# A decoder layer on one core: x and ctx transposed by VectorE from exchanged 32x32 blocks, not by TensorE

## The chip, the cores and the metric

The kernel runs on one core of a Trainium2 chip. A core has five engines with a queue each: TensorE (PE; its weight loads are listed apart as PEld), VectorE (DVE), ScalarE (ACT), GpSimd (POOL) and SyncE (SP, which here issues nearly all DMAs). They run side by side and meet only at semaphores. The metric is the device time of one execution in microseconds.

## The reference

One decoder layer with normalisation after each part, on x of 64 x 128 x 128 (batch, tokens, features) and ctx of 64 x 77 x 96, all fp32:

```
x = layernorm(x + attn(x))          # self attention, 16 heads of 8, in chunks of 16 tokens:
                                    # once over neighbours, once over every third token; both summed, then Wo
x = layernorm(x + cross(x, ctx))    # one head of 128 over 77 context tokens, softmax
x = layernorm(x + experts(x))       # 8 experts of 512: (silu(x Wg) * (x Wu)) Wd, all computed,
                                    # summed with weights router * gate, renormalised
```

Every matrix product over features needs its activations with the features on the partitions, that is transposed: xT (128 x tokens) for q, k and v, ctxT (96 x context tokens) for the cross attention's K and V.

## The kernel before

The batch is cut into 16 groups of four items (T = 4). The feed-forward of a group is 32 chunks (8 experts x 4): each has three gate matmuls, three up matmuls and three down matmuls of 512 columns on PE (`three`, L596; three each because the weights are split into a high and a low part, `wH` and `wL`). ACT makes the silu (L794) and the high part of the product (L781), DVE the product with up (L996), POOL the low part (L1099). The down matmuls of chunk n are issued three chunks later; the gate matmuls of chunk n wait for the product of chunk n-2.

The attention of group g is cut into named steps, and the table `AT` (L104) says for each engine at which chunk of group g-1's feed-forward and at which of three places in it (0 after gate, 1 after up, 2 after down) a step is issued. `walk` (L286) goes through the 32 chunks and issues both. Before the first feed-forward, `walk` runs attention of group 0 alone, together with 24 weight pieces (one a chunk: SP loads it four ahead, ACT casts it, L774, and POOL subtracts, L1086). After the last attention, the last feed-forward runs alone. So there is a start, fifteen periods with both, and an end.

The steps that matter here, in the order of a period:

- `xl` on SP (chunk 0, place 0; L339): when PE has transposed x and ctx of this group and POOL has added the bias to x, it loads x and ctx of the next group with the tokens on the partitions, `x_in` (L323) and `ctx_in` (L324), one DMA each.
- `xt` on PE (chunk 0, place 1; L454): four transposes of x (L460) and four of ctx (L462) into the two banks of a PSUM pair. On ACT (chunk 0, place 2) two copies bring them to SBUF, `xT` (L687) and `ctxT` (L690). On POOL `xb = x_in + bias_o` (L1030), which the first residual sum uses at chunk 16.
- `qk` and `vn` on PE (chunk 1, place 0; L470, L471, L501): the products for q, k and v.
- from these: POOL's masked copies of q (L1053, L1044), the scores (L441, chunks 3 and 7), a shuttle of V through DRAM on SP (chunks 1 to 7), softmax on DVE, ACT and POOL with DVE's block transpose of the weights (L908), weights times V (L532, chunks 11 to 16, 544 matmuls of 16 columns or fewer), then the rest: output product, cross attention, and at chunks 27 to 31 `x2t`, `rt` (the router's logits) and the split of the result into `x2H` and `x2L` (L765, L946) for the next period's feed-forward.

The PSUM results of the steps alternate between two pairs of banks in the order of the list `JOBS` (L79): each job takes the pair that the job before the last had, and the semaphore of a pair counts its jobs (`PAIR`, `DONE_AT`). The waits in the steps keep a job from writing a pair that is still being read.

Of the kernel before, what the change touches and what calls it, by code (L numbers as in the profile page):

```python
# [28 lines left out]
ACT = mybir.ActivationFunctionType  # L29
# [5 lines left out]
P = 128  # L35
# [4 lines left out]
BLK = 2 * CHUNK  # L40
PADT = 144
NLOC, NATR = 4, 5
NBLK = NLOC + NATR
T = 4
# [34 lines left out]
JOBS = ["xt", "qk", "vn", "sc_last", "sc0", "sc1", "av", "kv", "wo", "x1t", "qx", "sx", "pt", "ax", "x2t", "rt"]  # L79
# [9 lines left out]
def atrous_half(r):  # L89
# [49 lines left out]
def build_decoder(nc, x, ctx, cst, WqT, WkT, WvT, WoT, bq, bk, bv, bo, Wxq, Wxk, Wxv, bxq, bxk, bxv,  # L139
# [10 lines left out]
    PIECES = 3 * E  # L150
    assert L == P and D == P and F == 4 * P and NCH == 32 and G * T == B

    with ExitStack() as stack:
# [43 lines left out]
        x_in = sb("x_in", [P, T, P])  # L197
        xb = sb("xb", [P, T, P])
        ctx_in = sb("ctx_in", [LC, T, DC])
        xT = sb("xT", [P, T, PADT])  # L200
# [17 lines left out]
        ctxT = sb("ctxT", [DC, T * LC])  # L218
# [37 lines left out]
        x_loaded, ctx_loaded, out_stored = sem("x_loaded"), sem("ctx_loaded"), sem("out_stored")  # L256
        dve_setup, pe_bias, bias_ready, act_setup = sem("dve_setup"), sem("pe_bias"), sem("bias_ready"), sem("act_setup")
# [55 lines left out]
        def _(sp):  # L313
# [8 lines left out]
            def load(g):  # L322
                sp.dma_start(x_in[:, :, :], x[bass.ds(g * T, T)].rearrange("b t d -> t b d")).then_inc(x_loaded, 16)  # L323
                sp.dma_start(ctx_in[:, :, :], ctx[bass.ds(g * T, T)].rearrange("b t d -> t b d")).then_inc(ctx_loaded, 16)  # L324
# [11 lines left out]
            def run_att(g, first=False, last=False, before=None):  # L336
                def step(name, args):
                    if name == "xl" and not last:
                        sp.wait_ge(pair_done[PAIR["xt"]], done_at("xt", g))  # L339
                        sp.wait_ge(xb_ready, 2 * g + 1)  # L340
                        load(g + 1)
                    elif name == "vs":

# [66 lines left out]
            load(0)  # L410
            for n in range(4):
                load_piece(n)
# [14 lines left out]
        def _(pe):  # L427
# [9 lines left out]
            def run_att(g, first=False):  # L437
# [15 lines left out]
                def step(name, args):  # L453
                    if name == "xt":  # L454
                        pe.wait_ge(x_loaded, 16 * g + 16)
                        pe.wait_ge(ctx_loaded, 16 * g + 16)
                        pe.wait_ge(x2L_ready, g)
                        t = pair[PAIR["xt"]]
                        for b in range(T):
                            nc_pe.transpose(t[:, 0, b * P:(b + 1) * P], x_in[:, b, :], ident)  # L460
                        for b in range(T):
                            ins = nc_pe.transpose(t[0:DC, 1, b * LC:(b + 1) * LC], ctx_in[:, b, :],  # L462
                                                  ident[0:LC, 0:LC])
                        ins.then_inc(pair_done[PAIR["xt"]], 1)
                    elif name == "qk":
                        pe.wait_ge(xT_ready, g + 1)
                        pe.wait_ge(lg_ready, g)
                        t = pair[PAIR["qk"]]
                        src = xT[:, :, 0:P]
                        nc_pe.matmul(t[:, 0, :], wqT[:, :], src, start=True, stop=True)  # L470
                        nc_pe.matmul(t[:, 1, :], wkT[:, :], src, start=True, stop=True).then_inc(pair_done[PAIR["qk"]], 1)  # L471
                    elif name == "sc":
                        b, = args
                        pe.wait_ge(qbd_ready, T * g + b + 1)
                        if b == 0:
                            pe.wait_ge(vS_ready, g + 1)
                            pe.wait_ge(ctxT_ready, g + 1)
                        elif b == 2:
                            pe.wait_ge(s_ready, 3 * g + 1)
                            if g > 1:  # L480
                                pe.wait_ge(r3_ready, g - 1)
# [16 lines left out]
                    elif name == "vn":  # L498
                        t = pair[PAIR["vn"]]
                        for b in range(T):  # L500
                            ins = nc_pe.matmul(t[:, 0, b * P:(b + 1) * P], xT[:, b, 0:P],  # L501
                                               wvT[:, :],
                                               start=True, stop=True)
# [33 lines left out]
                    elif name == "kv":  # L537
# [3 lines left out]
                        nc_pe.matmul(t[:, 0, 0:T * LC], wxk[:, :], ctxT[:, :], start=True, stop=True)  # L541
                        for b in range(T):
                            ins = nc_pe.matmul(t[0:LC, 1, b * P:(b + 1) * P], ctxT[:, b * LC:(b + 1) * LC],
                                               wxv[:, :], start=True, stop=True)
# [8 lines left out]
                    elif name == "x1t":  # L553
                        pe.wait_ge(x1_ready, g + 1)
                        pe.wait_ge(kx_ready, g + 1)
                        pe.wait_ge(vx_ready, g + 1)
                        t = pair[PAIR["x1t"]]
                        transposes(t, x1, P).then_inc(pair_done[PAIR["x1t"]], 1)
                    elif name == "qx":
                        pe.wait_ge(x1T_ready, g + 1)  # L560
                        t = pair[PAIR["qx"]]
                        nc_pe.matmul(t[:, 0, :], wxq[:, :], x1T, start=True, stop=True).then_inc(pair_done[PAIR["qx"]], 1)  # L562
                    elif name == "sx":
                        pe.wait_ge(qx_ready, g + 1)
                        pe.wait_ge(kx_ready, g + 1)
                        t = pair[PAIR["sx"]]
                        for b in range(T):
                            ins = nc_pe.matmul(t[:, 0, b * LC:(b + 1) * LC], QxT[:, b, :], KxT[:, b, :],  # L568
                                               start=True, stop=True)
                        ins.then_inc(pair_done[PAIR["sx"]], 1)  # L570
                    elif name == "pt":
                        pe.wait_ge(ex_ready, g + 1)
                        t = pair[PAIR["pt"]]
                        transposes(t, Px, LC).then_inc(pair_done[PAIR["pt"]], 1)
                    elif name == "ax":
                        pe.wait_ge(pxT_ready, g + 1)
                        pe.wait_ge(vx_ready, g + 1)
                        t = pair[PAIR["ax"]]
                        for b in range(T):
                            ins = nc_pe.matmul(t[:, 0, b * P:(b + 1) * P], PxT[:, b, :], Vx[:, b, :],  # L580
                                               start=True, stop=True)
                        ins.then_inc(pair_done[PAIR["ax"]], 1)
                    elif name == "x2t":
                        pe.wait_ge(x2_ready, g + 1)
                        t = pair[PAIR["x2t"]]
                        transposes(t, x2[g % 2], P).then_inc(pair_done[PAIR["x2t"]], 1)
                    elif name == "rt":
                        pe.wait_ge(x2T_ready, g + 1)
                        t = pair[PAIR["rt"]]
                        for b in range(T):  # L590
                            ins = nc_pe.matmul(t[:, 0, b * 2 * E:(b + 1) * 2 * E], x2T[:, b * P:(b + 1) * P],
                                               wrg[:, :], start=True, stop=True)
                        ins.then_inc(pair_done[PAIR["rt"]], 1)
# [64 lines left out]
        def _(act):  # L658
# [15 lines left out]
            def run_att(g, first=False):  # L674
                def step(name, args):
# [6 lines left out]
                    elif name == "xt":  # L682
                        act.wait_ge(pair_done[PAIR["xt"]], done_at("xt", g))
                        if not first:
                            act.wait_ge(pair_done[PAIR["vn"]], done_at("vn", g - 1))
                        t = pair[PAIR["xt"]]
                        sc.copy(xT[:, :, 0:P], t[:, 0, :].rearrange("p (b t) -> p b t", b=T)).then_inc(xT_ready, 1)  # L687
                        if not first:
                            act.wait_ge(pair_done[PAIR["kv"]], done_at("kv", g - 1))
                        ins = sc.copy(ctxT[:, :], t[0:DC, 1, 0:T * LC])  # L690
                        ins.then_inc(ctxT_ready, 1)
# [125 lines left out]
        def _(dve):  # L817
# [11 lines left out]
            ve.memset(xT[:, :, P:PADT], 0.0)  # L829
# [25 lines left out]
            def run_att(g, first=False):  # L855
# [5 lines left out]
                def step(name, args):  # L861
                    if name == "qk":
# [75 lines left out]
                    elif name == "rt":  # L938
                        dve.wait_ge(pair_done[PAIR["rt"]], done_at("rt", g))
                        v = pair[PAIR["rt"]][:, 0, 0:T * 2 * E].rearrange("p (s e) -> p s e", e=E)  # L940
# [80 lines left out]
        def _(pool):  # L1021
# [3 lines left out]
            def run_att(g, first=False):  # L1025
                def step(name, args):
                    if name == "xt":
                        pool.wait_ge(x_loaded, 16 * g + 16)
                        pool.wait_ge(x2_ready, g)
                        po.tensor_tensor(xb[:, :, :], x_in[:, :, :],  # L1030
# [126 lines left out]
```

## Time and profile before

| | |
|---|---|
| median of three runs | 1582.34 us (1580.62 to 1582.35) |
| the profiled execution, own time | 1581.66 us |
| its span, first to last instruction | 1579.8 us |
| busy PE / DVE / ACT / POOL | 1501.6 / 863.8 / 981.1 / 1129.7 us |
| mean granted TensorE clock | 0.972 |

The own time holds 1.86 us around the span. Busy times are sums over the whole span; a period of attention beside feed-forward takes about 93 us, the start some 97 us. Line numbers (L460) are those of the code above.

### The profile page before, as it was taken

What the parts mean: (1) busy time and instruction counts of PE and PEld (TensorE: products, weight loads), DVE (VectorE), ACT (ScalarE), POOL (GpSimd) and SP (SyncE); (2) the same over time, 40 slices, a digit from 0 to 9 for tenths busy, and PEclk for the clock granted to TensorE, in tenths of its full rate; (3) what the DMA queues carried; (4) which work ended last, traced back from release to release, by engine and by line L of the source; (5) the groups of instructions that cost most, each with busy time, mean ns of one, the idle gap of its engine ahead of it and who ended that gap; (6) DMA issues with size and microseconds to landing.
All of it is one profiled execution on the core that took longest, in us unless ns stands there. A gap on an engine that the chain in (4) does not pass through costs nothing.

```text
span 1579.8 us, 42228 instructions
## 1 busy us (share of the span) xinstructions
PE 1501.6 (95%) x16902; PEld 1195.2 (76%) x16902; DVE 863.8 (55%) x1754; ACT 981.1 (62%) x1732; POOL 1129.7 (72%) x956
## 2 busy tenths in 40 slices
PE   4479999999999999999999999999999999999996
PEld 3357787878777787887877777777777877788775
DVE  3245564745557464565746556574555647456543
ACT  2345766666676666667656675765657566566753
POOL 4556786857678686776868677686867868576776
PEclk7579999999999999999999999999999999999998
DMA  4311121211112021120202112021211212111110
GB/s 107 108 48 30 37 49 34 58 29 49 43 28 57 28 60 33 46 47 26 59 28 56 37 43 50 21 64 29 52 35 37 48 35 57 29 42 42 28 40 21
DMA packets 145334, 69.93 MB, mean 44 GB/s; under 512 B 90866, under 2 KB 126708, under 8 KB 145140
## 3 DMA queue, kind: packets, MB, share of 16 engines
q1 hardware_dynamic: 143904, 66.80, 16.7%
q8 instruction: 135, 2.21, 0.6%
q10 hardware_dynamic: 1236, 0.44, 0.1%
q14 instruction: 59, 0.48, 0.1%
HBM read 55.35 MB, written 11.83 MB: 43 GB/s over the span
## 4 chain that ended last, share of the span: by engine, by line
PE 90%; ACT 4%; issue 3%; POOL 2%; DVE 1%; ACTq 0%; DMA 0%; POOLq 0%; DVEq 0%
PE ring L598 15%; PE ring L600 14%; PE ring L599 14%; PE y_ps L598 8%; PE y_ps L600 7%; PE y_ps L599 7%; PE pair L532 7%; PE pair L441 6%; PE pair L450 2%; ACT big L671 1%; PE pair L562 1%; PE pair L568 1%; PE pair L580 1%; PE pair L550 1%; PE pair L470 1%
## 5 line engine op out<-in xcount | busy, mean ns | idle before, releaser
L1099 POOL TENSOR_TENSOR hL<-sh,hH 128x512 fp32r<-128x512 f32 x512 | 658.0, 1290 | 278.9 <-ACT hH L781 275.8
L794 ACT ACTIVATE sh<-ring 128x512 f32<-128x512 f32 x512 | 305.9, 597 | 428.6 <-PE ring L600 427.8
L996 DVE TENSOR_TENSOR sh<-sh,ring 128x512 f32<-128x512 f32 x512 | 348.6, 681 | 332.4 <-PE ring L600 229.2
L598 PE MATMUL ring<-x2H,wH 128*128 128x512 f32 x1024 | 425.5, 416 | 4.7 <-DVE x2L L946 3.7
L600 PE MATMUL ring<-x2H,wL 128*128 128x512 f32 x1024 | 400.8, 391 | 0.7 <-issue 0.7
L599 PE MATMUL ring<-x2L,wH 128*128 128x512 f32 x1024 | 400.3, 391 | 0.0
L781 ACT CAST hH<-sh 128x512 fp32r<-128x512 f32 x512 | 313.8, 613 | 2.1 <-DVE sh L996 1.0
L598 PEld LDWEIGHTS ring<-x2H,wH 128*128 128x128 f32 x1024 | 192.8, 188 | 47.1 <-issue 7.4
L600 PEld LDWEIGHTS ring<-x2H,wL 128*128 128x128 f32 x1024 | 192.7, 188 | 43.7 <-issue 1.1
L599 PEld LDWEIGHTS ring<-x2L,wH 128*128 128x128 f32 x1024 | 193.3, 189 | 37.4 <-issue 4.4
L598 PE MATMUL y_ps<-hH,wH 128*128 128x512 f32 x512 | 216.1, 422 | 3.3 <-POOL hL L1099 2.1
L600 PE MATMUL y_ps<-hH,wL 128*128 128x512 f32 x512 | 200.3, 391 | 0.0
L599 PE MATMUL y_ps<-hL,wH 128*128 128x512 f32 x512 | 200.2, 391 | 0.0
L532 PEld LDWEIGHTS pair<-late,Vst 64*32 64x32 f32 x8704 | 104.3, 146 | 62.6 <-issue 62.6
L1095 POOL TENSOR_TENSOR ysum<-ysum,yexp 128x512 f32<-128x512 f32 x112 | 144.0, 1286 | 1.9 <-DVE yexp L975 1.9
L532 PE MATMUL pair<-late,Vst 64*32 64x16 f32 (+2 forms) x8704 | 116.4, 214 | 18.5 <-issue 18.1
L1044 POOL TENSOR_TENSOR qo<-qv,cs 128x1024 f32<-128x1024 f32 x64 | 120.5, 1894 | 0.0
L598 PEld LDWEIGHTS y_ps<-hH,wH 128*128 128x128 f32 x512 | 96.2, 188 | 27.8 <-issue 6.5
L600 PEld LDWEIGHTS y_ps<-hH,wL 128*128 128x128 f32 x512 | 96.1, 188 | 21.4
L441 PEld LDWEIGHTS pair<-late,qo 128*64 128x64 f32 x2304 | 89.7, 146 | 25.7 <-issue 16.2
L441 PE MATMUL pair<-late,qo 128*64 128x64 f32 x2304 | 99.4, 248 | 8.8 <-POOL qo L1053 4.6
L599 PEld LDWEIGHTS y_ps<-hL,wH 128*128 128x128 f32 x512 | 96.6, 189 | 14.0
(130 smaller groups left out, 1630.8 us busy)
## 6 DMA issues: line engine op xcount, KB each, us to landing
cwb<-cwd SPq DMA_DIRECT2D x128, 256.0 KB, 3.3
x_in<-in_x SPq DMA_DIRECT2D x16, 256.0 KB, 3.0
v_loc<-vS SPq DMA_DIRECT2D x64, 64.0 KB, 1.7
Vst<-v_loc SPq DMA_DIRECT2D x128, 32.0 KB, 1.9
out<-yo SPq DMA_DIRECT2D x16, 256.0 KB, 3.9
v_atr<-vS SPq DMA_DIRECT2D x48, 64.0 KB, 2.0
Vst<-v_loc SPq DMA_DIRECT2D x192, 8.0 KB, 1.8
Vst<-v_atr SPq DMA_DIRECT2D x128, 24.0 KB, 1.8
```

The source lines that it names most:

```text
L441: ins = nc_pe.matmul(bank[BLK * 2 * s:BLK * 2 * (s + 1)], q[s], keys(Kq[:, :, b, :], j, s), start=True, stop=True)
L450: ins = nc_pe.transpose(t[0:n_out, 0, b * k:(b + 1) * k], s, ident[0:k, 0:k])
L532: ins = nc_pe.matmul(t[BLK * x:BLK * (x + 1), bank, at:at + step_ * (k - 1) + 1:step_], Vcol[rows, b, j, x], Pt[rows, b, j, x // 2, x % 2, ...
L598: nc_pe.matmul(dst, wH[(slice(None), *w)][:, a:a + P], rh, start=start, stop=False)
L599: nc_pe.matmul(dst, wH[(slice(None), *w)][:, a:a + P], rl, start=False, stop=False)
L600: return nc_pe.matmul(dst, wL[(slice(None), *w)][:, a:a + P], rh, start=False, stop=stop)
L781: sc.copy(hH[:, n % 4, :], sh[:, n % 4, :]).then_inc(hH_ready, 1)
L794: sc.activation(sh[:, n % 4, :], ring[2 * (NCH * f + n) % 3][:, :], ACT.Silu).then_inc(silu_ready, 1)
L996: ve.tensor_tensor(sh[:, n % 4, :], sh[:, n % 4, :], ring[(2 * (NCH * f + n) + 1) % 3][:, :], ALU.mult)\
L1044: po.tensor_tensor(Qbd[:, b % 2], Qr[:, b, 0:SBLK].rearrange("p j (s k) -> p (j s) k", s=WIN) .unsqueeze(2).broadcast_to([P, n, QUAD, CHUNK]),
L1095: po.tensor_tensor(ysum[:, :, :], ysum[:, :, :], yexp[:, :, :], ALU.add).then_inc(sum_done, 1)
L1099: po.tensor_tensor(hL[:, n % 4, :], sh[:, n % 4, :], hH[:, n % 4, :].bitcast(F32), ALU.subtract)\
```

## The change

x is loaded twice: once as before, straight into `xb`, for the residual sum; and once, for xT, as 32x32 blocks whose places are exchanged (block (i, j) of an item goes to block (j, i)) while each block itself stays as it is. ctx is loaded in that way only, with its 77 tokens padded to 96 by zeros that are set once. DVE's block transpose turns every 32x32 block in place, and the result is xT and ctxT. PE's step `xt` and ACT's two copies go.

- SP: `xl` moves from chunk 0 to chunk 8 and issues 4 + 9 DMAs with runs of 128 bytes; it waits for this group's xT and ctxT. A new step `xb` at chunk 26 loads the rows; it waits for the second layer's statistics on DVE (step `ax`, chunk 23), after which `xb` is not read any more. At the start the same 13 + 1 DMAs stand ahead of the first four weight pieces.
- DVE: a new step `xt` at chunk 0, place 0, ahead of the product of chunk 0: two block transposes, 128x512 and 96x384.
- PE: `qk` waits for xT alone; `vn` takes over the waits for `x2L` and the logits. `kv` reads ctxT with a stride of 96 for 77.
- `JOBS` loses `xt` and `rt`, so the two PSUM pairs change their roles; `rt` writes into the second bank of `x2t`'s pair with a semaphore of its own.
- POOL adds the bias in place, `xb = xb + bias_o`, after the wait for the row load.

```diff
-JOBS = ["xt", "qk", "vn", "sc_last", "sc0", "sc1", "av", "kv", "wo", "x1t", "qx", "sx", "pt", "ax", "x2t", "rt"]
+JOBS = ["qk", "vn", "sc_last", "sc0", "sc1", "av", "kv", "wo", "x1t", "qx", "sx", "pt", "ax", "x2t"]
...
-    "PE": {("xt",): (0, 1), ("qk",): (1, 0), ...
+    "PE": {("qk",): (1, 0), ...
-    "ACT": {("xt",): (0, 2), ("qk",): (1, 0), ...
+    "ACT": {("qk",): (1, 0), ...
-    "DVE": {("qk",): (0, 1), ...
+    "DVE": {("xt",): (0, 0), ("qk",): (0, 1), ...
-    "SP": {("xl",): (0, 0), ("vs",): (1, 0), ... ("cs",): (28, 1)}}
+    "SP": {("xl",): (8, 0), ("vs",): (1, 0), ... ("cs",): (28, 1), ("xb",): (26, 0)}}
...
             def load(g):
-                sp.dma_start(x_in[:, :, :], x[bass.ds(g * T, T)].rearrange("b t d -> t b d")).then_inc(x_loaded, 16)
-                sp.dma_start(ctx_in[:, :, :], ctx[bass.ds(g * T, T)].rearrange("b t d -> t b d")).then_inc(ctx_loaded, 16)
+                for j in range(D // BLK):
+                    cut = slice(BLK * j, BLK * (j + 1))
+                    sp.dma_start(x_cut[cut, :, :].rearrange("p b (i d) -> p (b i) d", d=BLK),
+                                 x[bass.ds(g * T, T), :, cut].rearrange("b (i t) d -> t (b i) d", t=BLK))\
+                        .then_inc(x_loaded, 16)
+                if g == 0:
+                    sp.wait_ge(pad_zero, 1)
+                for j in range(DC // BLK):
+                    cut = slice(BLK * j, BLK * (j + 1))
+                    for i in range(LPAD // BLK):
+                        k = min(BLK, LC - BLK * i)
+                        sp.dma_start(ctx_cut[BLK * j:BLK * j + k, :, BLK * i:BLK * (i + 1)],
+                                     ctx[bass.ds(g * T, T), BLK * i:BLK * i + k, cut].rearrange("b t d -> t b d"))\
+                            .then_inc(ctx_loaded, 16)
+
+            def load_rows(g):
+                sp.dma_start(xb[:, :, :], x[bass.ds(g * T, T)].rearrange("b t d -> t b d")).then_inc(xb_loaded, 16)
...
                     if name == "xl" and not last:
-                        sp.wait_ge(pair_done[PAIR["xt"]], done_at("xt", g))
-                        sp.wait_ge(xb_ready, 2 * g + 1)
+                        sp.wait_ge(xT_ready, g + 1)
+                        sp.wait_ge(ctxT_ready, g + 1)
                         load(g + 1)
+                    elif name == "xb" and not last:
+                        sp.wait_ge(var_ready, 2 * g + 2)
+                        load_rows(g + 1)
...
-                    if name == "xt":
-                        pe.wait_ge(x_loaded, 16 * g + 16)
-                        pe.wait_ge(ctx_loaded, 16 * g + 16)
-                        pe.wait_ge(x2L_ready, g)
-                        t = pair[PAIR["xt"]]
-                        for b in range(T):
-                            nc_pe.transpose(t[:, 0, b * P:(b + 1) * P], x_in[:, b, :], ident)
-                        for b in range(T):
-                            ins = nc_pe.transpose(t[0:DC, 1, b * LC:(b + 1) * LC], ctx_in[:, b, :],
-                                                  ident[0:LC, 0:LC])
-                        ins.then_inc(pair_done[PAIR["xt"]], 1)
-                    elif name == "qk":
+                    if name == "qk":
                         pe.wait_ge(xT_ready, g + 1)
-                        pe.wait_ge(lg_ready, g)
...
                     elif name == "vn":
+                        pe.wait_ge(x2L_ready, g)
+                        pe.wait_ge(lg_ready, g)
...
-                        sc.copy(xT[:, :, 0:P], t[:, 0, :].rearrange("p (b t) -> p b t", b=T)).then_inc(xT_ready, 1)
...
-                        ins = sc.copy(ctxT[:, :], t[0:DC, 1, 0:T * LC])
-                        ins.then_inc(ctxT_ready, 1)
...
+                    if name == "xt":
+                        dve.wait_ge(x_loaded, 16 * X_DMAS * (g + 1))
+                        if not first:
+                            dve.wait_ge(pair_done[PAIR["vn"]], done_at("vn", g - 1))
+                        ve.transpose(xT[:, :, :].rearrange("p b t -> p (b t)"),
+                                     x_cut[:, :, :].rearrange("p b d -> p (b d)")).then_inc(xT_ready, 1)
+                        dve.wait_ge(ctx_loaded, 16 * CTX_DMAS * (g + 1))
+                        if not first:
+                            dve.wait_ge(pair_done[PAIR["kv"]], done_at("kv", g - 1))
+                        ve.transpose(ctxT[:, :, :].rearrange("p b t -> p (b t)"),
+                                     ctx_cut[:, :, :].rearrange("p b d -> p (b d)")).then_inc(ctxT_ready, 1)
...
-                        pool.wait_ge(x_loaded, 16 * g + 16)
-                        pool.wait_ge(x2_ready, g)
-                        po.tensor_tensor(xb[:, :, :], x_in[:, :, :],
+                        pool.wait_ge(xb_loaded, 16 * g + 16)
+                        po.tensor_tensor(xb[:, :, :], xb[:, :, :],
```

## Rows read from the trace of the kernel before

**Rows 1.** The page's busy times: busy us, share of the span, instructions

```profile
PE 1501.6 (95%) x16902; PEld 1195.2 (76%) x16902; DVE 863.8 (55%) x1754; ACT 981.1 (62%) x1732; POOL 1129.7 (72%) x956
```

**Rows 2.** The page's chain that ended last, by engine

```profile
PE 90%; ACT 4%; issue 3%; POOL 2%; DVE 1%; ACTq 0%; DMA 0%; POOLq 0%; DVEq 0%
```

**Rows 3.** Busy time of a stretch: length, PE, PEld, DVE, ACT, POOL, clock, DMA share, GB/s

```profile
1218.00:1311.00 93.00, 92.82 (x1058) 73.87 (x1057) 53.60 (x109) 60.99 (x108) 68.81 (x59) 1.00 0.17 43
```

**Rows 4.** Timeline of PE, chunks 0 to 2 of a period: start, duration, work

```profile
1309.42 0.39 PE L599 MATMUL ring<-x2L,wH 128*128 128x512 f32 x1
1309.65 0.39 PE L600 MATMUL ring<-x2H,wL 128*128 128x512 f32 x1
1309.88 0.60 PE L460 MATMUL pair<-cs,x_in 128*128 128x128 f32 x4
...
1310.86 0.40 PE L599 MATMUL y_ps<-hL,wH 128*128 128x512 f32 x1
...
1316.02 0.39 PE L598 MATMUL ring<-x2H,wH 128*128 128x512 f32 x1
```

**Rows 5.** The same view, chunk 0 of the first period

```profile
98.42 0.63 PE L599 MATMUL ring<-x2L,wH 128*128 128x512 f32 x1
98.85 0.63 PE L600 MATMUL ring<-x2H,wL 128*128 128x512 f32 x1
...
101.16 0.60 PE L599 MATMUL ring<-x2L,wH 128*128 128x512 f32 x1
```

**Rows 6.** Timeline of the start; in brackets: idle before it, and what ended that

```profile
9.43 0.15 DVE L836 TENSOR_SCALAR bv<-cols 128x1 f32<-128x1 f32 x1 [2.34 <-DMA yo<-in_bxv]
...
14.07 1.12 PE L460 MATMUL pair<-cs,x_in 128*128 128x128 f32 x4 [1.89 <-ACT bias_x L806]
...
16.38 2.08 PE L470 MATMUL pair<-xT,wqT 128*128 128x512 f32 x2 [0.68 <-ACT xT L687]
16.52 0.62 ACT L774 CAST wH<-sh 128x512 fp32r<-128x512 f32 x1
```

**Rows 7.** Timeline of DVE, the products of chunks 31 and 0

```profile
1308.09 0.68 DVE L996 TENSOR_TENSOR sh<-sh,ring 128x512 f32<-128x512 f32 x1
1310.15 0.69 DVE L996 TENSOR_TENSOR sh<-sh,ring 128x512 f32<-128x512 f32 x1 [1.38 <-PE ring L600]
```

**Rows 8.** Groups by line, DVE's transposes: count, busy us, mean ns, idle before

```profile
L908 DVE STREAM_TRANSPOSE late<-big 128x1152 f32<-128x1152 f32 x32 | 44.0, 1375 | 27.3 <-POOL big L1063 27.2
...
L964 DVE STREAM_TRANSPOSE cwT<-cw 128x32 f32<-128x32 f32 x16 | 3.4, 211 | 0.5
```

**Rows 9.** Timeline of POOL and DVE in the same period

```profile
1315.92 1.19 POOL L1053 TENSOR_TENSOR qo<-qv,cs 128x256 f32<-128x256 f32 x2 [1.25 <-ACT qv L705]
...
1338.78 3.91 POOL L1099 TENSOR_TENSOR hL<-sh,hH 128x512 fp32r<-128x512 f32 x3
...
1339.53 1.37 DVE L908 STREAM_TRANSPOSE late<-big 128x1152 f32<-128x1152 f32 x1
```

**Rows 10.** SP's DMA issues: two of its timeline, one by line (us to landing)

```profile
4.60 1.78 SPq L330 DMA_DIRECT2D sh<-in_w_gate  x4
...
1331.41 5.13 SPq L372 DMA_DIRECT2D Vst<-v_atr  x8
...
x_in<-in_x SPq DMA_DIRECT2D x16, 256.0 KB, 3.0
```

**Rows 11.** SP's DMA queue, 1332 to 1337 and 1313.5 to 1316.3: packets, MB, share

```profile
q1 hardware_dynamic: 1511, 0.18, 23.1%
...
q1 hardware_dynamic: 839, 0.38, 46.8%
```

**Rows 12.** PE's waits from 100 to 1480 us; the start's timeline

```profile
PE pair L532 <- issue: 3.2, 4, 1.1
...
49.92 1.76 PE L532 MATMUL pair<-late,Vst 64*32 64x16 f32 x127 [2.09 <-issue]
...
60.86 0.58 ACT L724 COPY qo<-pair 128x512 f32<-128x512 f32 x1 [7.30 <-PE pair L532]
```

More of the change, by code:

```diff
@@ L150, in build_decoder @@
     PIECES = 3 * E
+    LPAD = -(-LC // BLK) * BLK
+    X_DMAS, CTX_DMAS = D // BLK, DC // BLK * (LPAD // BLK)
     assert L == P and D == P and F == 4 * P and NCH == 32 and G * T == B
@@ L195, in build_decoder @@
         rows, ones = yo[0:1, 0:2, :].rearrange("p b d -> p (b d)"), yo[0:1, 2, :]
-        x_in = sb("x_in", [P, T, P])
+        x_cut = sb("x_cut", [P, T, P])
         xb = sb("xb", [P, T, P])
-        ctx_in = sb("ctx_in", [LC, T, DC])
-        xT = sb("xT", [P, T, PADT])
+        ctx_cut = sb("ctx_cut", [DC, T, LPAD])
+        xT = sb("xT", [P, T, P])
         late = sb("late", [P, NQ * T * PADT])
@@ L217, in build_decoder @@
         S = big[:, 0:T * NBLK * NQ * CHUNK].rearrange("p (b j g k) -> p b j g k", b=T, j=NBLK, g=NQ)
-        ctxT = sb("ctxT", [DC, T * LC])
+        ctxT = sb("ctxT", [DC, T, LPAD])
         KxT = sb("KxT", [P, T, LC])
@@ L256, in build_decoder @@
         x_loaded, ctx_loaded, out_stored = sem("x_loaded"), sem("ctx_loaded"), sem("out_stored")
+        xb_loaded, pad_zero, rt_done = sem("xb_loaded"), sem("pad_zero"), sem("rt_done")
         dve_setup, pe_bias, bias_ready, act_setup = sem("dve_setup"), sem("pe_bias"), sem("bias_ready"), sem("act_setup")
@@ L410, in _ @@
             load(0)
+            load_rows(0)
             for n in range(4):
@@ L453, in step @@
                 def step(name, args):
-                    if name == "xt":
-                        pe.wait_ge(x_loaded, 16 * g + 16)
-                        pe.wait_ge(ctx_loaded, 16 * g + 16)
-                        pe.wait_ge(x2L_ready, g)
-                        t = pair[PAIR["xt"]]
-                        for b in range(T):
-                            nc_pe.transpose(t[:, 0, b * P:(b + 1) * P], x_in[:, b, :], ident)
-                        for b in range(T):
-                            ins = nc_pe.transpose(t[0:DC, 1, b * LC:(b + 1) * LC], ctx_in[:, b, :],
-                                                  ident[0:LC, 0:LC])
-                        ins.then_inc(pair_done[PAIR["xt"]], 1)
-                    elif name == "qk":
+                    if name == "qk":
                         pe.wait_ge(xT_ready, g + 1)
-                        pe.wait_ge(lg_ready, g)
                         t = pair[PAIR["qk"]]
-                        src = xT[:, :, 0:P]
+                        src = xT[:, :, :]
                         nc_pe.matmul(t[:, 0, :], wqT[:, :], src, start=True, stop=True)
@@ L476, in step @@
                             pe.wait_ge(vS_ready, g + 1)
-                            pe.wait_ge(ctxT_ready, g + 1)
                         elif b == 2:
@@ L498, in step @@
                     elif name == "vn":
+                        pe.wait_ge(x2L_ready, g)
+                        pe.wait_ge(lg_ready, g)
                         t = pair[PAIR["vn"]]
                         for b in range(T):
-                            ins = nc_pe.matmul(t[:, 0, b * P:(b + 1) * P], xT[:, b, 0:P],
+                            ins = nc_pe.matmul(t[:, 0, b * P:(b + 1) * P], xT[:, b, :],
                                                wvT[:, :],
@@ L540, in step @@
                         t = pair[PAIR["kv"]]
-                        nc_pe.matmul(t[:, 0, 0:T * LC], wxk[:, :], ctxT[:, :], start=True, stop=True)
+                        nc_pe.matmul(t[:, 0, 0:T * LC], wxk[:, :], ctxT[:, :, 0:LC], start=True, stop=True)
                         for b in range(T):
-                            ins = nc_pe.matmul(t[0:LC, 1, b * P:(b + 1) * P], ctxT[:, b * LC:(b + 1) * LC],
+                            ins = nc_pe.matmul(t[0:LC, 1, b * P:(b + 1) * P], ctxT[:, b, 0:LC],
                                                wxv[:, :], start=True, stop=True)
@@ L588, in step @@
                         pe.wait_ge(x2T_ready, g + 1)
-                        t = pair[PAIR["rt"]]
+                        t = pair[PAIR["x2t"]]
                         for b in range(T):
-                            ins = nc_pe.matmul(t[:, 0, b * 2 * E:(b + 1) * 2 * E], x2T[:, b * P:(b + 1) * P],
+                            ins = nc_pe.matmul(t[:, 1, b * 2 * E:(b + 1) * 2 * E], x2T[:, b * P:(b + 1) * P],
                                                wrg[:, :], start=True, stop=True)
-                        ins.then_inc(pair_done[PAIR["rt"]], 1)
+                        ins.then_inc(rt_done, 1)
                 return step
@@ L681, in step @@
                                 .broadcast_to([P, NQ, T, PADT - P])).then_inc(pad_ready, 1)
[L682 to L686, printed above, removed]
-                        sc.copy(xT[:, :, 0:P], t[:, 0, :].rearrange("p (b t) -> p b t", b=T)).then_inc(xT_ready, 1)
-                        if not first:
-                            act.wait_ge(pair_done[PAIR["kv"]], done_at("kv", g - 1))
-                        ins = sc.copy(ctxT[:, :], t[0:DC, 1, 0:T * LC])
-                        ins.then_inc(ctxT_ready, 1)
                     elif name == "qk":
@@ L826, in link @@
                 dve.wait_ge(s, base + links[which])
-            ve.memset(xT[:, :, P:PADT], 0.0)
+            ve.memset(ctx_cut[:, :, LPAD - BLK:], 0.0).then_inc(pad_zero, 1)
             ve.memset(qv[:, :], 0.0)
@@ L861, in step @@
                 def step(name, args):
-                    if name == "qk":
+                    if name == "xt":
[9 more added lines that the diff above has]
+                                     ctx_cut[:, :, :].rearrange("p b d -> p (b d)")).then_inc(ctxT_ready, 1)
+                    elif name == "qk":
                         dve.wait_ge(pair_done[PAIR["qk"]], done_at("qk", g))
@@ L938, in step @@
                     elif name == "rt":
-                        dve.wait_ge(pair_done[PAIR["rt"]], done_at("rt", g))
-                        v = pair[PAIR["rt"]][:, 0, 0:T * 2 * E].rearrange("p (s e) -> p s e", e=E)
+                        dve.wait_ge(rt_done, g + 1)
+                        v = pair[PAIR["x2t"]][:, 1, 0:T * 2 * E].rearrange("p (s e) -> p s e", e=E)
                         lk(ve.tensor_reduce(lmax[:, :], v, AX, ALU.max))
```

10 rows, old and new, of the table AT are left out of this document.

## The prediction

> **What bounds the kernel now.** I read the page's busy times first, then the chain that ended last, then the stretch table of one period, then the order of time around the edit. TensorE (PE) is busy for 95% of the span [rows 1] and holds 90% of the chain that ended last [rows 2]. In a stretch of 93.00 us, about one steady period, it is busy for 92.82 at a granted clock of 1.00, while DVE has 53.60, ACT 60.99 and POOL 68.81 [rows 3]. So in the fifteen periods that run attention of group g beside the feed-forward of group g-1, an instruction taken off PE is worth its time on PE, if nothing behind it becomes late; and an instruction given to DVE costs nothing if it stands in one of DVE's gaps. The start is another matter: there group 0 runs alone as a chain through all engines, and each link counts.
>
> **The change, part by part.**
>
> *Transposes off PE.* In a steady period the eight transposes stand between the last up-matmul of chunk 0 and the first down-matmul. The usual step from matmul to matmul is 0.23 us (1309.42 to 1309.65). From the last up-matmul (1309.65) to the second down-matmul (1310.86) it is 1.21, where two usual steps would be 0.46: the transposes take 0.75 us [rows 4]. 16 groups of four items have 16 such places: 14 of this kind, one in the first period with feed-forward, where PE's step is still 0.43, and one at the start. In the first such period the same stretch is 98.85 to 101.16, 2.31 less 0.86, so 1.45 us [rows 5]. 14 x 0.75 + 1.45 = 11.95 us.
>
> Does PE then wait for something else? q/k matmuls need xT, which DVE now has ready before chunk 0's product; down-matmuls of this place need split activations that were finished two chunks before; POOL stood idle for 1.25 us ahead of its first work on q [rows 9], more than the 0.75 by which q now comes earlier. So the 0.75 goes through. vn's two added waits (the router's logits, x2's low part) are for work that ended before chunk 0 began.
>
> *Copies off ACT.* Two copies a group go. ACT is busy for 60.99 of 93 [rows 3] and PE did not wait on them in a steady period; I count nothing there.
>
> *Transposes on DVE.* The trace has the same operation twice: 128x1152 in 1375 ns and 128x32 in 211 [rows 8], so 1.04 ns an element and 0.18 us for each instruction. 512 elements: 0.71 us; 384: 0.58; together 1.29. They stand between chunk 31's product (1308.09, ends 1308.77) and chunk 0's (1310.15), where DVE sat idle for 1.38 us [rows 7]: they fit by 0.09. The lower bound is nothing (a gap that hides them); the upper, if each cost what 1152 elements cost, is 2.75 us, which makes chunk 0's product 1.37 late (end 1312.21 for 1310.84). The next on PE that needs it is chunk 2's gate matmul at 1316.02 [rows 4], 0.75 earlier after the change: 3 us are left. I take 0 in both cases. DVE's transposes don't slow POOL: three of POOL's subtractions ran in 3.91 us, 1.30 each as ever, while DVE's large transpose ran beside the second [rows 9].
>
> *Loads.* Per group two DMAs become fourteen: 4 for x and 9 for ctx at chunk 8, 1 for the rows of x at chunk 26. An issue on SP takes 0.45 (1.78 for four) to 0.64 us (5.13 for eight) [rows 10], so the 13 hold SP for 6 to 8 us. Queued behind them on SP is the expert-share load of chunk 12, which is used at chunk 18: it may come 2 us later at no cost. The wait ahead of the 13 (xT and ctxT of this group) is long met. The row load waits for the second statistics of DVE (step at chunk 23); behind it stand only the share load of chunk 28 and the router's store at 28, and POOL needs it at chunk 0 of the next period: six chunks of cover. In data it is some 3000 packets of 128 bytes. A window with nearly only such packets shows 1511 in 23.1% of 16 engines x 5 us, 12 ns each; one with x_in's 512-byte rows 839 in 46.8% of 2.8 us, 25 ns each [rows 11]. So x in 2048 small packets takes 2048 x 12 / 16 = 1.6 us against 0.8 for 512 rows. In a steady period this has 24 chunks to hide in.
>
> A rule of the Trainium skill speaks against this part: "VectorE: DVE Perf Modes", section "The three transpose paths", says that a plain DMA whose access pattern does the rearranging is 19 times slower than the crossbar's. The packet times above don't bear that out for pieces of 128 contiguous bytes; what it would do is in the second rival.
>
> *The start.* Before: first transpose at 14.07, q matmul at 16.38 [rows 6]. After, q can start as soon as the biases are there, at 14.07, if xT is ready: DVE begins its four short set-up operations at 9.43; SP, which issues the pieces from 4.60 after two loads of 0.45 [rows 10], begins x at about 3.7 and has its four DMAs out by 5.5; the transpose is 0.71. So 2.31 us go, and what follows (POOL's query masks, the V shuttle on SP) is a chain from q and V and moves along. Bounds: nothing, if the weight pieces, now issued 11 x 0.45 + 0.4 = 5.4 us later, hold ACT up (first cast at 16.52, pieces issued from 4.60 [rows 6, 10]; after: issued from 10, due at 14); and 2.31 + 2.34, since DVE's set-up waited 2.34 us for the last parameters [rows 6], which now share the queues with lighter traffic. I take 2.31, what the rows show removed. The 13 loads for group 1 also stand ahead of pieces 12 to 15 on SP; ACT had 7.30 us idle behind those [rows 12], more than 13 x 0.45 - 2.31 = 3.5.
>
> **Sum.** 11.95 + 2.31 = 14.26 us. Own time of the profiled run 1581.66: 1567.4. The median of the runs lies 0.68 above it: 1568.1, so 1568.
>
> **The rivals.**
>
> *1. PE's instructions come late (other side).* PE's attention-times-V stretch (chunks 11 to 16) issues 544 small matmuls with a weight load each. At the start, with nothing else between them, PE ran 127 of them and then stood 2.09 us with no releaser, and again [rows 12]: that looks like the fetch of instructions, in blocks. In the periods it shows as only four waits, 3.2 us in all, the longest 1.1. The change puts 3000 packets just ahead of this stretch, on the same DMA engines. If they delay the fetch so that each period gets a stall like that of the start, 15 x 2.09 = 31 us come on top: 1599. With the longest of the periods' stalls, 15 x 1.1 = 16.5: 1585, within 0.2% of before. It decides from 14.26 / 15 = 0.95 us a period. For it: the waits that the periods have sit on this very line. Against: 3000 packets x 12 ns on 16 engines are 2.3 us of work, issued over 6 to 8 us from chunk 8, so most of it is gone when the stretch begins. The page "Runtime: NRT & Kernel Launch" of the Trainium skill, section "Instruction fetch mechanics", has blocks of 256 instructions fetched ahead over the sequencer's own DMA queue, and the crossing "mostly hidden". The block agrees (127 matmuls and their loads are 254), "hidden" doesn't at the start; by the rule this rival would have no chance. By the rows I give it 8 in 100 for slower and 5 for no change.
>
> *2. The cut loads land late.* If they went one packet at a time instead of on 16 engines, x of group 0 would take 2048 x 12 ns = 25 us, xT would be there at 29.3 for 14.07, 15.2 later: 1583. At the 25 ns of a larger packet it would be 51 us, xT at 55.6, 41.5 later: 1610. It decides from 14.26 us of delay. For it speaks that each DMA writes only 32 partitions; against it, that the small packets of rows 11 come from DMAs of 16 partitions and kept their 12 ns on many engines at once. 4 in 100, half of it slower. (The skill's factor of 19, put on x_in's 3.0 us to landing [rows 10], gives 57 us, an estimate, and some 1615; the trace of before has no such load.)
>
> *3. PE stands where the transposes were.* Then only the start gains: 1580. For it would speak a PE idle for others in the periods; rows 3 show 0.2 us in 93. 4 in 100.
>
> **How the numbers follow.** Forecast 79 in 100, own range: 2.3 either way for the start, and PE's present fetch stalls (3.2) gone or doubled: 1562 to 1574. Towards the small form of rival 1 I reach to 1577. Within 0.2% (3.2 us) is about what can't be told from no change. Faster: the forecast and a little of rival 1, 0.80; same: 5 + 2 + 4, 0.11; slower: 8 + 2 less what rounding took, 0.09.
>
> **What would show it.** Right: period 92.1 us; PE's step from up to down matmul 0.23 at chunk 0; two DVE transposes near 0.71 and 0.58 us in the gap, chunk 0's product at most 0.2 later; q matmul of group 0 near 14; the first feed-forward matmul 2.3 earlier. Wrong: more "issue" idle on the attention-times-V line, DVE transposes over 2 us, an ACT or POOL row ahead of the scores at chunk 3, or pieces holding ACT at the start.

## The result, and the profile after

The changed kernel takes 1563.4 us, the median of four runs (1562.7 to 1567.76); the kernel before, run beside it, 1582.34 (1580.62 to 1583.27, four runs). The ratio is 0.9887, with a 95% interval of 0.9867 to 0.9907: faster by 18.9 us. Forecast were 14.3 us and 1568.0, range 1562 to 1577. The profiled execution took 1562.7 us, its span is 1560.9; the span before was 1579.8, so the two traces too differ by 18.9 us, and can be laid side by side.

First the page of after: busy times, the chain that ended last by engine, and two DMA issues (KB each, us to landing). They answer to [rows 1, 2, 10].

```profile
PE 1488.4 (95%) x16774; PEld 1182.9 (76%) x16774; DVE 881.4 (56%) x1786; ACT 967.3 (62%) x1700; POOL 1130.1 (72%) x956
...
PE 90%; ACT 3%; issue 2%; POOL 2%; DVE 1%; ACTq 0%; DMA 0%; POOLq 0%; DVEq 0%
...
x_cut<-in_x SPq DMA_DIRECT2D x64, 64.0 KB, 2.8
xb<-in_x SPq DMA_DIRECT2D x16, 256.0 KB, 2.8
```

128 instructions fewer on PE (16 x 8), 32 fewer on ACT, 32 more on DVE: the change does what it says. PE stays the bound at 95%. DVE's share rose and the time fell all the same: PE's busy time went down by 13.2 us.

Next one steady period in the stretch table of after (length, PE, PEld, DVE, ACT, POOL, clock, DMA share, GB/s), against [rows 3]:

```profile
1210.08:1302.17 92.09, 91.90 (x1050) 73.06 (x1052) 54.70 (x113) 60.03 (x105) 68.74 (x59) 1.00 0.21 46
```

PE is still busy for all but 0.2 us, at the same clock; DVE has 1.1 more, ACT 0.96 less. The period itself is to be read from a landmark that comes once in each. The chain that ended last has, in each period, the scores that chunk 3 issues last (62 or so of their 64 small matmuls in one piece): after, first and last of the fifteen,

```profile
103.18 2.49 PE pair L463 x62
...
1395.61 2.49 PE pair L463 x62
```

and before at 109.77 and 1415.53. Fourteen periods took 1305.76 us before and 1292.43 after. A period without a stall was 92.86 and is 92.11.

The place of the change on PE, after (start, duration, work), against [rows 4]:

```profile
1291.03 0.39 PE L610 MATMUL ring<-x2L,wH 128*128 128x512 f32 x1
1291.25 0.39 PE L611 MATMUL ring<-x2H,wL 128*128 128x512 f32 x1
1291.48 0.39 PE L609 MATMUL y_ps<-hH,wH 128*128 128x512 f32 x1
1291.71 0.39 PE L610 MATMUL y_ps<-hL,wH 128*128 128x512 f32 x1
```

From the last up-matmul to the second down-matmul it is now 0.46, two usual steps, where it was 1.21. On DVE at the same place ([rows 7] before):

```profile
1289.73 0.68 DVE L1008 TENSOR_TENSOR sh<-sh,ring 128x512 f32<-128x512 f32 x1
1290.32 0.70 DVE L867 STREAM_TRANSPOSE xT<-x_cut 128x512 f32<-128x512 f32 x1
1290.95 0.53 DVE L872 STREAM_TRANSPOSE ctxT<-ctx_cut 96x384 f32<-96x384 f32 x1
1291.75 0.69 DVE L1008 TENSOR_TENSOR sh<-sh,ring 128x512 f32<-128x512 f32 x1 [0.27 <-PE ring L611]
```

Both transposes stand in the gap, and DVE then still waits 0.27 us for PE: chunk 0's product isn't late. POOL's idle time ahead of its first work on q is 0.53 where it was 1.25 [rows 9]: the 0.75 by which q comes earlier ate most of it.

The start of after, engines mixed, with the idle time and its releaser (what ended the wait) in brackets, against [rows 6]:

```profile
7.95 0.15 DVE L837 TENSOR_SCALAR bv<-cols 128x1 f32<-128x1 f32 x1 [0.79 <-DMA yo<-in_bxv]
8.55 0.71 DVE L867 STREAM_TRANSPOSE xT<-x_cut 128x512 f32<-128x512 f32 x1
...
12.59 2.08 PE L480 MATMUL pair<-xT,wqT 128*128 128x512 f32 x2 [1.89 <-ACT bias_x L807]
13.16 0.62 ACT L775 CAST wH<-sh 128x512 fp32r<-128x512 f32 x1 [0.62 <-DMA sh<-in_w_gate]
...
91.71 0.76 PE L609 MATMUL ring<-x2H,wH 128*128 128x512 f32 x1 [3.72 <-DVE x2L L958]
```

q's matmul starts 3.79 us earlier (16.38 before), the first feed-forward matmul 4.87 earlier (96.58 before, the same 3.72 us of idle ahead of it). The difference of the spans, from landmark to landmark:

| part | forecast | measured |
|---|---|---|
| start, up to the first feed-forward matmul | -2.31 | -4.87 |
| from there to the scores of chunk 3 in the first period | -1.45 | -1.72 (109.77 - 96.58 = 13.19; 103.18 - 91.71 = 11.47) |
| fourteen periods | -10.5 | -13.33 |
| rest, to the end | 0 | +1.0 |
| sum | -14.3 | -18.9 |

### The profile page after: what moved, and what is told of

The parts are those of the page before. It is cut to its first block, busy times and chain, and to the rows that moved or that the text cites. A ratio compares the mean times of both kernels' runs of the same rounds, so it can differ in the third digit from the quotient of the medians.

```text
span 1560.9 us, 42148 instructions
## 1 busy us (share of the span) xinstructions
PE 1488.4 (95%) x16774; PEld 1182.9 (76%) x16774; DVE 881.4 (56%) x1786; ACT 967.3 (62%) x1700; POOL 1130.1 (72%) x956
## 4 chain that ended last, share of the span: by engine, by line
PE 90%; ACT 3%; issue 2%; POOL 2%; DVE 1%; ACTq 0%; DMA 0%; POOLq 0%; DVEq 0%
PE ring L609 15%; PE ring L611 14%; PE ring L610 14%; PE y_ps L609 8%; PE y_ps L610 7%; PE y_ps L611 7%; PE pair L543 7%; PE pair L463 6%; PE pair L472 2%; ACT big L682 1%; PE pair L573 1%; PE pair L579 1%; PE pair L591 1%; PE pair L561 1%; PE pair L480 1%
```

## The experiments

The kernels ran in two sets, each beside the kernel before: that took 1579.31 us (median of nine) beside e1 to e4, and 1580.77 (of seven) beside e5 to e8. e8 was run once, the others in three or five rounds. All but e8 start from the changed kernel.

**e1: the transposes back on PE.** Eight transposes of constants, of the same shapes, stand in the old place in the fifteen periods; the start stays as changed.

```diff
+ "PE": {("again",): (0, 1), ("qk",): (1, 0), ...
+ if name == "again" and not first:
+     pe.wait_ge(x2L_ready, g); pe.wait_ge(lg_ready, g)
+     t = pair[PAIR["vn"]]
+     for b in range(T): nc_pe.transpose(t[:, 0, b * P:(b + 1) * P], ident, ident)
+     for b in range(T): nc_pe.transpose(t[0:DC, 1, b * LC:(b + 1) * LC], ident[0:LC, 0:DC], ident[0:LC, 0:LC])
```

> The changed kernel with eight transposes put back on PE at chunk 0 of the fifteen periods (of constants; nobody reads them). Theory: PE bounds the periods, so the 0.75 us a period come back, 15 x 0.77 = 11.5 us: about 1575, and the periods are 92.9 us again. Rival: the gain came from what went with the transposes (ACT's two copies, the exchanged roles of the two PSUM pairs); then it stays at 1563.

Measured: 1574.91 us (1572.69 to 1576.35), ratio to before 0.9968 (0.9956 to 0.9981). That is 12.5 above the unchanged copy of after (e4, 1562.45). PE's timeline in e1:

```profile
1303.41 0.40 PE L619 MATMUL ring<-x2H,wL 128*128 128x512 f32 x1
1303.64 0.60 PE L481 MATMUL pair<-cs 128*128 128x128 f32 x4
1304.08 0.43 PE L483 MATMUL pair<-cs 77*96 77x77 f32 x4
1304.31 0.47 PE L617 MATMUL y_ps<-hH,wH 128*128 128x512 f32 x1
1304.62 0.39 PE L618 MATMUL y_ps<-hL,wH 128*128 128x512 f32 x1
```

1.21 us again from up to second down. So the PE time is all there is to a steady period: 14 x 0.75 = 10.5 of the 12.5, and in the traces the fourteen periods of e1 take 10.6 us more than those of e4. What is left to before, 1579.31 - 1574.91 = 4.4 us, is of the size of the start: the first feed-forward matmul of e1 is at 91.60, 4.98 ahead of that of before.

**e2: three times the packets, in the worst place.** The cut loads move from chunk 8 to chunk 12, into the attention-times-V stretch, and four more sets of such DMAs (x of three items, 1536 packets of 128 bytes a set) follow in each period but the last, each set behind the landing of the last: 6144 on top of the 3000.

```diff
- "SP": {("xl",): (8, 0), ...
+ "SP": {("xl",): (12, 1), ...
+ if g > 0:
+     for n in range(4): load_spare(g, n)
```

> The changed kernel with the 13 cut loads moved from chunk 8 to chunk 12, and behind them in each period four times 1536 more packets of 128 bytes into a spare tile, so that small packets run all through the attention-times-V stretch (chunks 11 to 16). Theory: PE's instruction fetch doesn't suffer from them; 1563, give or take 3 us for the few stalls that there are. Rival (instructions come late behind small packets): at least one stall of 1.1 to 2.1 us on the attention-times-V line in each period, 1580 to 1595.

Measured: 1564.46 us (1561.18 to 1565.38), ratio 0.9900 (0.9883 to 0.9918). SP's issues of one period of e2, then the load of its DMA queue from 1324 to 1345 us (packets, MB, share of 16 engines), then PE's waits in the periods (us in all, times, longest; `issue` means that the profile shows nothing PE waited for):

```profile
1325.95 1.97 SPq L338 DMA_DIRECT2D x_cut<-in_x  x4
1327.96 5.12 SPq L347 DMA_DIRECT2D ctx_cut<-in_ctx  x9
1333.13 15.21 SPq L331 DMA_DIRECT2D spare<-in_x  x16
```

```profile
q1 hardware_dynamic: 7917, 1.21, 33.6%
```

```profile
PE pair L557 <- issue: 2.9, 4, 1.9
```

After has 1180 packets at 14.3% in the same window. Nearly seven times that beside PE's small matmuls gave no more stalls than in e4 (2.9 us in four). Rival 1 falls: these packets don't hold up PE's instructions. The stalls on this line take 2.0 to 4.1 us of the periods in the ten profiled executions: 3.2 before [rows 12], 2.0 in after, 2.9 in e4, which is the same kernel. They come at a few fixed places, and an execution has most of them, not always all: before and e8, with the same PE work in the periods, both stand near 988, 1174 and 1362 us; after, e4, e6 and e7 near 414 to 421, 881 and 1343, each at two or three of these.

**e3 and e6: six and two pairs of transposes on DVE.** Every pair in the fifteen periods is repeated (6 in e3, 2 in e6), each linked to the last by a semaphore.

```diff
+ for k in range(1 if first else 6):
+     if k: link_again(ins)
+     ins = ve.transpose(xT..., x_cut...)
```

> The changed kernel with each of DVE's two transposes done six times in the periods (each after the one before has ended). Theory: the cover behind the gap is finite: 5 x 1.23 us and ten waits are more than 6.2 us, of which 0.27 still fit into the gap; chunk 0's product then ends near 1298.4 in the period where it ended at 1292.44, and chunk 2's gate matmul stood at 1296.85: at least 1.6 us a period, with the scores behind K perhaps 4: 1587 to 1625. Rival: DVE is busy for 55 of 92 us only, so it finds the time elsewhere: 1563 to 1566.

> The changed kernel with each of DVE's two transposes done twice in the periods. Theory: about 1.4 us more, 0.27 of it in the gap; chunk 0's product ends some 1.1 later, at 1293.6, well ahead of chunk 2's gate matmul (1296.85): 1563, no change. Rival: the gap is all the cover there is; then 1.1 x 15 = 16 us: 1580.

Measured: e3 1615.81 us (1610.95 to 1616.71), ratio 1.0223 (1.0202 to 1.0244), so 53.4 above e4, 3.56 for each of fifteen periods. e6 1563.68 (1561.74 to 1567.1), ratio 0.9895 (0.9876 to 0.9915): no different from after. DVE and PE in e3:

```profile
1335.20 4.43 DVE L877 STREAM_TRANSPOSE xT<-x_cut 128x512 f32<-128x512 f32 x6
1339.56 3.57 DVE L886 STREAM_TRANSPOSE ctxT<-ctx_cut 96x384 f32<-96x384 f32 x6
1339.69 1.12 PE L480 MATMUL pair<-xT,wqT 128*128 128x512 f32 x2 [1.76 <-DVE xT L877]
...
1343.06 0.65 DVE L1023 TENSOR_TENSOR sh<-sh,ring 128x512 f32<-128x512 f32 x1
1347.20 0.50 PE L609 MATMUL ring<-x2H,wH 128*128 128x512 f32 x1 [0.39 <-ACT sh L795]
```

and DVE in e6:

```profile
1290.72 1.45 DVE L877 STREAM_TRANSPOSE xT<-x_cut 128x512 f32<-128x512 f32 x2
1292.10 1.14 DVE L886 STREAM_TRANSPOSE ctxT<-ctx_cut 96x384 f32<-96x384 f32 x2
1293.16 0.64 DVE L1023 TENSOR_TENSOR sh<-sh,ring 128x512 f32<-128x512 f32 x1
```

Two pairs make chunk 0's product about 1.0 us later (allowing for a period that starts 0.40 later than the one shown of after), and PE doesn't feel it. So there is room for a whole second pair of transposes. With six the size came out as expected, but not the place: the first late one is q's matmul, which waits 1.76 us for xT itself, and only then an up-matmul of the feed-forward, chunk 3's, which waits 0.39 for ACT's silu. From the first up-matmul of chunk 0 to the scores at chunk 3 PE took 12.51 us in e3 (1335.70 to 1348.21) and 9.55 in after (1290.80 to 1300.35): 2.96 of the 3.56. Another 0.37 lies between the scores of chunk 3 and those of chunk 7 (11.05 us for 10.68), and the two make the 3.33 by which a steady period is longer (95.44 for 92.11). The rest is not in the steady periods: 1.0 us in the start, 1.0 behind the last scores, and two periods of 98.6 and 98.7, in which a stall in attention-times-V (1.26 and 1.43 us) is followed by a stretch at a granted clock of 0.50 (911.4 to 914.8 behind the first).

**e4: the changed kernel, unchanged,** beside e1 to e3.

> The changed kernel once more, on the chip of these runs, to compare them with: 1563, with two to five stalls on the attention-times-V line that need not stand in the same periods as before.

Measured: 1562.45 us (1561.71 to 1563.4), ratio 0.9892 (0.9877 to 0.9907): the result repeats, 16.9 us of it here.

**e5: the start one wait shorter.** In the changed kernel q's first matmul waits for the biases, which PE and ACT prepare; only the later steps use them. The wait moves behind group 0's attention.

```diff
- pe.wait_ge(bias_ready, 1)
  ...
  walk("PE", None, run_att(0, first=True))
+ pe.wait_ge(bias_ready, 1)
```

> The changed kernel, but PE waits for ACT's copies of the biases only ahead of the first feed-forward, not ahead of group 0's q. Theory: the start is a chain from q, and q waits there for 1.89 us on copies that it doesn't need; q starts at 10.7 to 10.9 in place of 12.59 and all that follows comes 1.7 us earlier: 1561.7. Rival: the first weight piece (cast at 13.16) or POOL (free at 15.1) is next: under 0.5 us.

Measured: 1563.43 us (1561.85 to 1564.68), ratio 0.9891 (0.9875 to 0.9907): not told apart from after. Its start did move, as the timeline of e5 shows:

```profile
10.01 2.08 PE L479 MATMUL pair<-xT,wqT 128*128 128x512 f32 x2
...
89.42 0.77 PE L608 MATMUL ring<-x2H,wH 128*128 128x512 f32 x1 [3.73 <-DVE x2L L958]
```

q starts 2.58 us before that of after. In the seven profiled executions with the start of after (its own, e1 to e4, e6, e7), q is at 12.21 to 12.59 and the first feed-forward matmul at 90.65 to 91.72; e5's is 1.2 to 2.3 earlier. Some 0.2 to 0.6 of it is not the edit's: DVE's set-up began at 7.33 there, at 7.57 to 7.95 in the others. The profiled execution (1564.68, the slowest of the four) lost it again in the periods: PE's stalls there were 3.9 us, and behind the longest, 1.97 us that ended at 881.40, the granted clock was 0.50 from 882.80 to 886.20, so that this period took 95.9. The forecast of 1561.7 isn't borne out: e6 and e7, run beside it with the start unchanged, took 1563.68 and 1563.77. Whether this version beats after is open.

**e7: ACT's two copies back.** Two copies of nearly the old sizes (128x448 for 128x512, and 96x308 as before), from SBUF into a spare tile, at the old place in the periods.

```diff
+ "ACT": {("again",): (0, 2), ("qk",): (1, 0), ...
+ sc.copy(idle[:, :], wH[:, 0, 0, 0:448].bitcast(F32)).then_inc(again_link, 1)
+ act.wait_ge(again_link, g)
+ sc.copy(idle[0:DC, 0:T * LC], wH[0:DC, 0, 0, 0:T * LC].bitcast(F32))
```

> The changed kernel with two copies of 448 and 308 columns put back on ACT at chunk 0 of the periods (of weights into a spare tile). Theory: ACT is not on the path there: 1563. Rival: ACT's copies were a part of the gain: up to 15 x 1.0 us, 1578.

Measured: 1563.77 us (1563.63 to 1564.39), ratio 0.9895 (0.9878 to 0.9912). In the trace of e7 ACT does them one after the other, and its next silu follows at once:

```profile
1293.28 0.57 ACT L695 COPY idle<-wH 128x448 f32<-128x448 f32 x1
1293.88 0.45 ACT L697 COPY idle<-wH 96x308 f32<-96x308 f32 x1
1294.33 0.60 ACT L800 ACTIVATE sh<-ring 128x512 f32<-128x512 f32 x1
```

That is 1.0 us a period, 15 in all, on an engine that isn't the bound; e6 and e5 beside it took 1563.68 and 1563.43, so the 15 us show up nowhere.

**e8: the kernel before, with its first weight pieces late.** SP waits for DVE's set-up ahead of the four pieces instead of behind them, so that the parameters travel without them, as in after. Nothing else changes.

```diff
+ sp.wait_ge(dve_setup, 1)
  ... # the four load_piece(n)
- sp.wait_ge(dve_setup, 1)
```

> The kernel before, with its first four weight pieces issued only when DVE's set-up is done. Theory: the parameters landed 1.48 us earlier after the change (DVE's set-up at 7.95 for 9.43) because the pieces no longer stood beside them in the queues; so here the set-up begins at 7.9 to 8.1 and the first transposes at 12.6 for 14.07. Rival: it was the cut loads of x; then the set-up stays at 9.4.

Measured, one run: 1581.64 us, span 1579.6. Start of e8:

```profile
8.12 0.15 DVE L836 TENSOR_SCALAR bv<-cols 128x1 f32<-128x1 f32 x1 [1.03 <-DMA yo<-in_bxv]
...
12.77 1.12 PE L460 MATMUL pair<-cs,x_in 128*128 128x128 f32 x4 [1.89 <-ACT bias_x L806]
```

The set-up begins 1.31 us before that of [rows 6], the first transpose 1.30, and the first feed-forward matmul is at 94.79, 1.79 earlier. Its total shows nothing of it: its fourteen periods took 1307.6 us for 1305.8, which undoes the 1.79, and one run can't tell a gain of this size.

## Why the prediction was right, and where its sizes were off

*Transposes off PE: right.* Removed where PE is busy without a gap, their time goes through in full: 0.75 us a period forecast, 0.75 read (92.86 to 92.11), and e1 gives it back.

*The first period: the mechanism holds, but part of the 1.72 is luck.* 1.45 was forecast, 1.72 read, and all of it lies between the first feed-forward matmul and chunk 1's q (5.24 us before, 96.58 to 101.82; 3.52 after, 91.71 to 95.23). PE comes there from the thinly used last part of the start, where the granted clock is 0.50 (80 to 91 us in after), the lower of the two levels, and the clock rises while PE works through chunk 0. The stretch table shows it in two pieces of 2.70 us from the first feed-forward matmul on (columns as above), of after,

```profile
91.70:94.40 2.70, 2.69 (x6) 2.13 (x7) 0.94 (x2) 0.60 (x1) 0.00 (x0) 0.50 0.05 6
94.40:97.10 2.70, 2.70 (x10) 1.60 (x9) 0.69 (x1) 1.10 (x2) 0.49 (x1) 0.95 0.29 97
```

and of before:

```profile
96.60:99.30 2.70, 2.70 (x7) 2.02 (x8) 0.00 (x0) 0.60 (x1) 0.00 (x0) 0.50 0.05 6
99.30:102.00 2.70, 2.70 (x13) 2.45 (x12) 0.69 (x1) 0.90 (x2) 0.00 (x0) 0.58 0.29 102
```

The granted clock is 0.50 in the first piece of both. In the second it is 0.95 without the transposes and 0.58 with them. That isn't the transposes' doing, since the rise comes at another moment in each execution. In e7, which has no transposes there either, the second piece (93.69 to 96.39) has 0.50, and the two q matmuls take 1.91 us, where they take 1.02 in after:

```profile
94.54 0.63 PE L612 MATMUL ring<-x2H,wL 128*128 128x512 f32 x1
94.96 1.91 PE L481 MATMUL pair<-xT,wqT 128*128 128x512 f32 x2
```

In e8, which has the transposes, the same piece (97.49 to 100.19) has 0.74. From the first feed-forward matmul to the V matmuls of chunk 1, where the clock is up in all of them, it takes 6.96 us before, 6.75 in e8 and 6.78 in e1, with the transposes; without them 5.23 in after, 5.64 in e4, 6.18 in e2, 6.24 in e6 and 6.66 in e7. So taking them off gave 0.1 to 1.7 us here, 0.8 in the mean of these executions. The prediction priced them at the slow step in full and let the clock rise at the same matmul in both kernels; after's 1.72 came from the earliest rise of all ten.

*Copies, loads, DVE: right.* The copies are worth nothing (e7), nor do the loads cost anything (e2); SP was held for 6.5 us by the thirteen issues, within the 6 to 8. The two transposes took 0.70 and 0.53 us for 0.71 and 0.58; they fitted with 0.27 to spare for 0.09. Only the account of what would be late next was incomplete: it named the feed-forward product, and left out that q's matmul needs xT itself, which comes first (e3).

*The start: mechanism right, term under-sized.* This is the term whose size was furthest off: 2.31 us forecast, 4.87 read, and 4.9 to 5.9 in the seven executions that have this start. 3.79 of it is there at q's matmul: 2.31 of removed transposes and copies, and 1.48 from parameters that landed sooner (set-up at 9.43 before, 7.95 after). The prediction had that as a bound (up to 2.34) and took nothing of it; the nearest cause was in the rows, since DVE waited on exactly these loads. e8 shows the cause, in one execution: the weight pieces that used to travel with the parameters; without them the kernel before gets 1.31 of the 1.48. The other 1.1 us came behind q. PE's waits with no releaser in the start's attention-times-V fell from 14.8 to 13.5 us, which is of that size. The two executions with the old start have 14.8 and 14.2 (e8), the seven with the new one 12.5 to 13.7, so some of it may go with the change; that stays open.

*The fourteen periods: 13.33 for 10.5.* The 2.8 beyond 14 x 0.75 are stalls: the excess of stalled periods over the undisturbed one was 5.7 us in the profiled run of before and 2.9 in that of after, with single stalled periods about 1 us longer than their neighbours in either kernel. Whether the change has a part in it is open. With the old periods e8 has 7.5; with the new ones e6 has 3.0, e4 and e7 3.7, e2 4.1, e5 6.5; but e1, which has its transposes back, has 3.8. The prediction allowed for these stalls in its range. The whole gain was 16.9 us with e4 and 17.0 to 17.1 with e6 and e7, so the 18.9 of the first pair stands at the upper end. The last 1.0 us went the other way, behind the last scores; it isn't the change's, since this stretch takes 164.3 us in e6 as in before.

*The rivals.* Rival 1 (late instructions) falls by e2. Its price was misread: the 2.09 us of [rows 12] stand ahead of the 127 matmuls, and behind them it is 3.12 (up to 54.80); 15 such stalls would be 47 us, not 31, and e2 shows neither. Rival 2 (cut loads late): a cut load of 64 KB, 512 packets, landed in 2.8 us, where one packet after the other at 12 ns would be 6.1; xT was ready at 9.26, and q's matmul at 12.59 waited for the biases instead. The 57 us that the prediction worked out as an estimate from the Trainium skill ("VectorE: DVE Perf Modes", section "The three transpose paths") are not there. That section gives its factor of 19 for the case that the innermost stride at the destination is large, which the prediction left out; these loads write runs of 128 contiguous bytes, so the measured landing decides, and no run here shows the strided case. Rival 3 (PE stands anyway) falls by e1.

## What to carry to other kernels

Where the bounding engine had no idle time, an instruction taken off it was worth just the step it left in the timeline, and the engine that took the work over cost nothing while it had a gap there: read both from the rows, and ask who needs the moved result first, not only who stands behind it. A block exchange in the load and a 32x32 transpose on DVE make a full transpose, at the price of small packets, which was none here, where the load has a period to land. At a start where one engine waits for small parameters, the order of the large loads beside them counted for 1.3 us. And a stretch in which the clock changes can't be priced from one execution of each kernel: the same PE work took 5.2 to 6.7 us here.

## What the runs showed of the hardware

At the start, with nothing between them, PE's small matmuls with a weight load each stand again and again with no releaser (12.5 to 14.8 us in all; twice behind 127 of them in after, for 2.20 and 2.82 us). In the periods they do so a few times (2.0 to 4.1 us), mostly at the same places in executions with the same PE work; 7917 small packets in 21 us beside them made no difference. PE's granted clock was 0.50 (1.2 GHz) in the last part of the start, where PE stood idle most of the time (80 to 90.9 us in after). PE was busy without a gap from the first feed-forward matmul on, and the clock came back to 1.00 behind that matmul by 2.9 us (after) to 5.9 us (e7) without the transposes, and by 4.1 (e8) to 5.0 us (before) with them. Three times a stall in a period, of 1.26 and 1.43 us in e3 and of 1.97 in e5, was followed by a stretch at 0.50; one of 1.86 in e2 was not.
